# One pipeline of sixteen steps in the last attention, earlier entry to the PSUM banks, merged bias products, and spare products on TensorE

### What does this kernel compute?

```python
def ttt_filter(scores):
    int_scores = (jnp.abs(scores) * 1618.0).astype(jnp.int32)
    mod9 = int_scores % 9
    chaos = (mod9 == 0) | (mod9 == 3) | (mod9 == 6)
    return scores * jnp.where(chaos, PHI_INV, 1.0)
def qrt_damping(x):
    return jnp.sin(C1 * x) * jnp.exp(-(x * x) / PHI) + jnp.cos(C2 * x)
scores = jnp.einsum('bhqd,bhkd->bhqk', q, k) / jnp.sqrt(64)
attn = jax.nn.softmax(ttt_filter(scores), axis=-1)
attn = attn * qrt_damping(attn)
ctx = jnp.einsum('bhqk,bhkd->bhqd', attn, v)
return ctx @ Wo + bo
# around it: h = h + mamba, h + moe0, h + attn1, h + ffn1, h + attn2,
#            h + moe2, h + attn3 (above), h + moe3, each of layernorm(h)
```

### What does the change do?

Four things are changed. `attn3` makes all sixteen steps in one pipeline, then all sines and cosines; ScalarE makes all copies of turned weights, VectorE all whole turns and one evening out of three slots, and `frac` shares `e`'s memory. `attn3` and `ffn3` start products on the low banks before the shared ones are free, and signal the low banks earlier. The bias products of four tiles become one (in the mamba layer and in the first expert layer). `spare` makes products that nobody reads, at named places on TensorE. `TURNS` is fitted to the new counts in `attn3`.

```diff
+def spare(pe, w, bank, count):
+    for _ in range(count):
+        pe.matmul(bank[96:128, 0:256].rearrange("p (a b) -> p a b", a=2), w.ident[:, 0:32],
+                  w.ident[:, :].unsqueeze(1).broadcast_to([128, 2, 128]), start=True, stop=True)
...
# mamba, tensor (and with f0_bg before the gate products in ffn0)
+            pe.matmul(rows4(S), w.ones_row[:, 0:TP], per_tile(w.out_b), start=True, stop=False)
             for u in range(U):
-                o = S[0:TP, u * D:(u + 1) * D]
-                pe.matmul(o, w.ones_row[:, 0:TP], w.out_b[:, :], start=True, stop=False)
-                last = pe.matmul(o, y[:, g, u * TP:(u + 1) * TP], w.outT[:, :], start=False, stop=True)
+                last = pe.matmul(S[0:TP, u * D:(u + 1) * D], y[:, g, u * TP:(u + 1) * TP], w.outT[:, :],
+                                 start=False, stop=(u == U - 1))
...
         for g in range(GROUPS):
             pe.wait_ge(mix_read, GROUPS)
+            spare(pe, w, S, 2)
             pe.wait_ge(mixed, g + 1)
...
+            spare(pe, w, S, 1)          # before each group of fc2
...
+            spare(pe, w, ps[5], 2)      # ffn0, before each group of gates
...
# attn1, tensor
+        spare(pe, w, ps[4], 4)
         pe.wait_ge(feat_ready, 4 * GROUPS)
...
+            spare(pe, w, ps[4], 4 if b == NB - 1 else 1)
             pe.wait_ge(probs_ready, 4 * b + 4)
...
     def pe_turn_maxima(self, pe, blk, k):     # ffn1 and ffn2a
+        if k == 0:
+            spare(pe, self.w, self.w.psum[4], 4 if blk == self.blocks - 1 else 1)
         pe.wait_ge(self.max_ready, 2 * self.per * (blk + 1))
...
+        spare(pe, w, S, 2)                    # ffn1
         pe.wait_ge(sm.o_read, sm.halves)
...
+        spare(pe, w, ps[4], 4)                # ffn2a
         pe.wait_ge(rope_read, 2 * GROUPS)
...
+            spare(pe, w, S, 1 if g else 2)    # ffn2a, each group
             pe.wait_ge(sm.o_read, sm.halves)
...
# ffn3, tensor
+        layer.enter_low(pe)
+        for q in range(4):
+            hidden(q)
+            yield
         layer.enter_shared(pe)
...
+        act.wait_ge(hid_ready, 8 * GROUPS)    # ffn3, scalar
+        act.sem_inc(w.low_read, 1)
...
# attn3
-    STEPS = G * PAIRS
+    STEPS = BATCHES * PAIRS
...
-    e, z, frac, damp = (sb(n, [128, STEPS] + step) for n in ("e", "z", "frac", "damp"))
+    e, z, damp = (sb(n, [128, STEPS] + step) for n in ("e", "z", "damp"))
+    frac = e
...
         yield from head_tensor(pe, w, st, xn_ready, turned, xT_ready)
-        layer.enter_shared(pe)
-        layer.enter(pe)
+        layer.enter_low(pe)
...
-            if i == 2 or i == 3:
-                pe.wait_ge(q_ready, i - 1)
-                pe.wait_ge(k_ready, i - 1)
-            elif i >= 5:
+            if i in (3, 5, 6, 7):
                 pe.wait_ge(q_ready, i)
                 pe.wait_ge(k_ready, i)
+            elif i == 2:
+                layer.enter_shared(pe)
+                layer.enter(pe)
...
         def even_out(j):
-            i = j % STEPS
             dve.wait_ge(recip_ready, j + 1)
-            for m in range(SLOTS):
-                last = dve.tensor_scalar(e[:, i, m, :], e[:, i, m, :], total[:, i, m:m + 1], TURN, ALU.mult, ALU.mult)
-            last.then_inc(even_ready, 1)
+            dve.scalar_tensor_tensor(out=e[:, j, :, :], in0=e[:, j, :, :], scalar=TURN, in1=wide(total[:, j, :], SEQ),
+                                     op0=ALU.mult, op1=ALU.mult).then_inc(even_ready, 1)
...
         for i in range(STEPS):                # scalar, second phase
             sines(i)
             yield
             cosines(i)
             yield
+            if i % 2 == 0 and i < 3 * PAIRS:
+                values(2 + i // 2)
+                if i == 10:
+                    act.wait_ge(v_ready, 2 * BATCHES)
+                    act.sem_inc(w.low_read, 1)
+                yield
...
-        for i in range(STEPS + 4):
-            if i < STEPS:
-                exponentials(STEPS + i)
-                yield
...
-        for i in range(STEPS):
-            sines(STEPS + i)
-            yield
-            cosines(STEPS + i)
-            yield
```

More of the change, by code:

```diff
@@ L695, in bank, with rows4, per_tile @@
         return ps[ring[q % 2]][:, 0:COLS]
+    def rows4(bank):
+        return bank[0:TP, 0:U * D].rearrange("p (u n) -> p u n", u=U)
+    def per_tile(row):
+        return row[:, :].unsqueeze(1).broadcast_to([1, U, D])
     def decay_bank(q):
@@ L814, in tensor @@
         for g in range(GROUPS):
+            spare(pe, w, S, 1)
             if g:
                 pe.wait_ge(ffn_ready, g)
+            pe.matmul(rows4(S), w.ones_row[:, 0:TP], per_tile(w.fc2_b), start=True, stop=False)
             for u in range(U):
-                o = S[0:TP, u * D:(u + 1) * D]
                 for c in range(2):
-                    pe.matmul(o, hid[:, g, c, u * TP:(u + 1) * TP], w.fc2T[:, c, :], start=(c == 0), stop=False)
-                last = pe.matmul(o, w.ones_row[:, 0:TP], w.fc2_b[:, :], start=False, stop=True)
+                    last = pe.matmul(S[0:TP, u * D:(u + 1) * D], hid[:, g, c, u * TP:(u + 1) * TP], w.fc2T[:, c, :],
+                                     start=False, stop=(u == U - 1 and c == 1))
             last.then_inc(fc2_ps, 1)
@@ L1086, in find_first, with combine @@
         yield
-def combine(dve, w, st, gates, prod, y_ps, y_read, summed, h_ready, banks):
+def combine(dve, w, st, gates, prod, y_ps, y_read, summed, h_ready, banks, all_read):
     NT = GROUPS * U
@@ L1102, in combine @@
             if i == NT:
-                dve.sem_inc(w.low_read, 1)
-                dve.sem_inc(w.shared_read, 1)
+                for read in all_read:
+                    dve.sem_inc(read, 1)
             dve.tensor_reduce(st.xn[:, i - 1, :], prod[:, (i - 1) % 2, :, :].rearrange("p e n -> p n e"), X, ALU.add
@@ L1154, in tensor @@
             layer.enter_shared(pe)
+            spare(pe, w, ps[5], 2)
             pe.wait_ge(hid_ready, 2 * g + 2)
+            pe.matmul(ps[4 + g][0:TP, 0:U * 8].rearrange("p (u e) -> p u e", u=U), w.ones_row[:, 0:TP],
+                      w.f0_bg[:, :].unsqueeze(1).broadcast_to([1, U, 8]), start=True, stop=False)
             for u in range(U):
-                o = ps[4 + g][0:TP, u * 8:(u + 1) * 8]
                 for c in range(2):
-                    pe.matmul(o, hid[:, g, c, u * TP:(u + 1) * TP], w.f0_Wg[:, c, :], start=(c == 0), stop=False)
-                last = pe.matmul(o, w.ones_row[:, 0:TP], w.f0_bg[:, :], start=False, stop=True)
+                    last = pe.matmul(ps[4 + g][0:TP, u * 8:(u + 1) * 8], hid[:, g, c, u * TP:(u + 1) * TP],
+                                     w.f0_Wg[:, c, :], start=False, stop=(u == U - 1 and c == 1))
             last.then_inc(logit_ps, 1)
@@ L1239, in vector @@
         v_step.wait(dve)
-        yield from combine(dve, w, st, hot, prod, y_ps, y_read, summed, h_ready, Y_BANKS)
+        yield from combine(dve, w, st, hot, prod, y_ps, y_read, summed, h_ready, Y_BANKS,
+                           (w.low_read, w.shared_read))
         layer.leave(dve, "vector", h_ready, GROUPS)
@@ L1275, in tensor, with hidden @@
         yield from head_tensor(pe, w, st, xn_ready, turned, xT_ready)
+        layer.enter_low(pe)
+        def hidden(q):
+            g, e = q // 8, q % 8
+            pe.wait_ge(xT_ready, g + 1)
+            if q >= 4:
+                pe.wait_ge(hid_ready, q - 3)
+            pe.matmul(ps[q % 4][:, 0:COLS], w.f3_W1[:, e, :], xT[:, g, :], start=True, stop=True
+                      ).then_inc(h_ps, 1)
+        for q in range(4):
+            hidden(q)
+            yield
         layer.enter_shared(pe)
@@ L1283, in tensor @@
             yield
[L1284 to L1289, removed]
+        for q in range(4, 8 * GROUPS):
+            hidden(q)
             yield
@@ L1368, in vector @@
         v_step.wait(dve)
-        yield from combine(dve, w, st, hot, prod, y_ps, y_read, summed, h_ready, Y_BANKS)
+        yield from combine(dve, w, st, hot, prod, y_ps, y_read, summed, h_ready, Y_BANKS, (w.shared_read,))
         layer.leave(dve, "vector", h_ready, GROUPS)
@@ L2878, in scaled, with v_bank @@
         return ps[SCALED + j % 2][:, 0:SLOTS * SEQ]
[L2880 to L2888, removed]
     def q_bank(i):
-        return 6 if i >= 4 else 4 if i % 2 else 2
+        return 6 if i >= 4 else (0, 2, 4, 4)[i]
+    def v_bank(i):
+        return OTHER + i if i < 2 else (i - 2) % 4
     def flat(t, j):
@@ L2924, in values @@
         def values(i):
-            if i >= 2:
-                pe.wait_ge(v_ready, i - 1)
+            if i >= 6:
+                pe.wait_ge(v_ready, i - 3)
+            elif i >= 2:
+                pe.wait_ge(filtered, STEPS)
             else:
@@ L2945, in turn_scaled @@
             if j >= 2:
[L2946 to L2949, removed]
+                pe.wait_ge(z_ready, j - 1)
+            wide_rows = flat(e, j)
             for slot, at in enumerate((0, SEQ + REST, FIRST)):
```

(213 more changed lines are left out.)

53 lines of the change are left out of this document (13 added, 40 removed), and 6 rows, old and new, of the table TURNS.

### What did one profiled run look like?

One profiled execution on the slowest core, in us unless ns is written; L12 is line 12 of the kernel. 1 busy time (PEld: TensorE's weight loads), 2 busy tenths in 40 slices (PEclk: granted clock), 3 DMA queues, 4 the chain that ended last, 5 costly groups with the idle time before them and its releaser, 6 DMA issues.

```text
span 1102.8 us, 17660 instructions
## 1 busy us (share of the span) xinstructions
PE 877.5 (80%) x6344; PEld 522.0 (47%) x6344; DVE 772.4 (70%) x1886; ACT 458.8 (42%) x1001; POOL 156.4 (14%) x182
## 2 busy tenths in 40 slices
PE   3676678999887878879785877899988759766897
PEld 1233235634566656567363655433354325523465
DVE  7885785575677662794486557666697896978665
ACT  1662761211421215316342422232287774878432
POOL 1361361100000202002243420000000000000000
PEclk7797796588979889989697988698986556675599
DMA  7000000000000000000000000000000000000000
GB/s 229 29 1 1 0 1 0 1 0 1 1 1 2 1 2 3 1 2 2 1 1 0 1 2 1 1 1 1 1 1 1 1 1 1 1 0 1 1 8 7
DMA packets 3000, 8.54 MB, mean 8 GB/s; under 512 B 1593, under 2 KB 1593, under 8 KB 2721
## 3 DMA queue, kind: packets, MB, share of 16 engines
q1 hardware_dynamic: 2914, 7.41, 2.2%
HBM read 7.08 MB, written 0.34 MB: 7 GB/s over the span
## 4 chain that ended last, share of the span: by engine, by line
PE 44%; DVE 26%; ACT 8%; issue 6%; POOL 1%; DVEq 0%; ACTq 0%; POOLq 0%
PE banks L2723 3%; PE banks L1169 3%; PE banks L2742 3%; DVE ffn_maxima L1878 2%; PE banks L1656 2%; PE banks L1288 2%; PE banks L1938 2%; PE banks L1814 2%; DVE attn_damp L3283 2%; DVE attn_damp L3277 1%; DVE attn_e L3248 1%; DVE attn_frac L3265 1%; PE banks L1829 1%; ACT L3380 1%; DVE attn_probs L1551 1%
## 5 line engine op out<-in xcount | busy, mean ns | idle before, releaser
L599 POOL TENSOR_TENSOR sums<-sums,neg_half 82x4 f32<-82x4 f32 x44 | 44.7, 1028 | 591.3 <-DVE sums L556 591.3
L719 POOL TENSOR_TENSOR mamba_drive<-mamba_spread_b,mamba_dtx 128x328 f32<-128x328 f32 x64 | 56.6, 889 | 57.8 <-ACT mamba_spread_b L875 28.7
L1000 DVE TENSOR_TENSOR_SCAN mamba_state<-banks,mamba_drive 128x328 f32<-128x328 f32 x64 | 53.5, 836 | 11.9 <-issue 6.5
L784 PE MATMUL banks<-mamba_prod,p_embed 128*128 128x328 f32 x128 | 50.3, 479 | 4.3 <-DVE mamba_y L991 3.3
L2965 PE MATMUL banks<-attn_frac,attn_vals 100*64 100x164 f32 x128 | 26.1, 506 | 34.1 <-DVE attn_frac L3288 34.1
L1965 ACT ACTIVATE ffn_probs<-banks 82x984 f32<-82x984 f32 x32 | 30.7, 983 | 50.4 <-PE banks L1829 50.1
L3380 ACT ACT_TABLE_LOAD x27 | 34.6, 1283 | 29.6 <-DVE ffn_z L1215 12.5
L2781 ACT ACTIVATE ffn2b_act<-banks 128x328 f32<-128x328 f32 (+1 forms) x44 | 19.5, 444 | 59.3 <-PE banks L2723 59.3
L1656 PE MATMUL banks<-low,xT 128*82 128x512 f32 x64 | 34.7, 679 | 10.5 <-issue 8.6
L2800 DVE TENSOR_TENSOR ffn2b_hh<-ffn2b_act,banks 128x328 f32<-128x328 f32 (+1 forms) x44 | 21.7, 496 | 30.1 <-PE banks L2723 20.1
L2723 PE MATMUL banks<-ffn2a_x2T,p_rest 64*128 64x328 f32 (+1 forms) x176 | 41.3, 549 | 0.8 <-DVE ffn2b_hh L2800 0.5
(11 more groups left out here) (438 smaller groups left out, 2376.3 us busy)
## 6 DMA issues: line engine op xcount, KB each, us to landing
p_rest<-p_rest_dram SPq DMA_DIRECT2D x1, 2476.0 KB
low<-p_low_rest_dram SPq DMA_DIRECT2D x1, 1524.5 KB
patches<-p_patches_dram SPq DMA_DIRECT2D x3, 288.0 KB, 3.7
p_pairs<-p_pairs_dram SPq DMA_DIRECT2D x1, 514.0 KB
p_scan<-p_scan_dram SPq DMA_DIRECT2D x1, 419.5 KB
p_narrow_rest<-p_narrow_rest_dram SPq DMA_DIRECT2D x1, 381.0 KB
h<-p_text_dram SPq DMA_DIRECT2D x2, 164.0 KB
out_dram<-h SPq DMA_DIRECT2D x4, 82.0 KB
```

The lines of the kernel that those rows point to most:

```text
L599: pool.tensor_tensor(sums, sums, half, ALU.pow).then_inc(rstd_ready, 1)
L719: pool.tensor_tensor(drive[:, q % 3, :], spread_b[:, q % 3, :], dtx[:, g, :], ALU.mult).then_inc(drive_ready, 1)
L784: pe.matmul(S[:, 0:COLS], w.ident[:, :], prod[:, q % 3, :], start=(q % QG == 0), stop=(q % QG == QG - 1)).then_inc(y_sum, 1)
L1000: dve.tensor_tensor_scan(state[:, q % 3, :], decay_bank(q), drive[:, q % 3, :], 0.0, ALU.mult, ALU.add).then_inc(scanned, 1)
```

### How fast was the old version?

| | |
|---|---|
| PE (matmul) busy | 877.5 us, 80% |
| DVE (VectorE) busy | 772.4 us, 70% |
| ACT (ScalarE) busy | 458.8 us, 42% |
| chain that ended last | PE 44%, DVE 26%, ACT 8%, issue 6% |
| table loads of ACT (L3380) | 27 of 1283 ns |
| copies of turned weights on DVE (L3254), 840 to 1060 us | 12 of 670 ns |

### What did the forecast say?

Bound by VectorE where most edits are, by TensorE's products and hand-overs elsewhere. Gains of 14 (last attention), 9 (seams), 3 (spare products) and 1 (merged bias) sum to 27 us, giving 1096 us, range 1074 to 1117 us.

### Faster or slower?

New time over old: 0.9465, so faster.

The changed kernel took 1052.35 us (median of 4 runs, 1049.35 to 1057.6) against 1115.14 us before (4 runs, 1106.98 to 1130.39): ratio 0.9465, 95% interval 0.9357 to 0.9573. Executions of one kernel fall into a faster and a slower state; ratios here compare the faster ones alone and medians take all, so the two differ a little. The forecast was 1096 us. The two profiled spans are 1102.8 and 1047.6 us, 55.2 us apart.

What follows compares the result with a forecast made beforehand.

Steps and rivals of the forecast that it cites:

- spare products, put at +3 us net: On TensorE, mostly ahead of waits: some 90 products nobody reads win granted clock; gain less delays about 3 us.
- Merged bias products, put at 1 us: Bias products merged on TensorE were to add 1 us to the gain.
- 14 us for its work: Last attention, both streams: one pipeline saves a seam, two table loads and VectorE work; 18 us in all, 14 counted.
- 9 us for the seams: Entry by banks starts next products early: 4 us off at each of two seams, 1 to 2 at the last layer.
- The way to the other side: Most spare products outlast waits, 0.5 us each: 45 us lost against 24 gained, 1144 us; slower by over 2%: 0.07.

### Why was the prediction wrong?

**Main cause.** The kernel got 5.4% faster, and most of that came from the spare products and from the merged bias products on TensorE, not from the last attention, on which the forecast of 1096 us was built. The spare products worked by a higher granted clock, the merged ones mostly by a shorter chain after the scan. Taking only the spare products out of the changed kernel cost 34 us (1052.35 to 1086.24 us) and let the mean granted clock fall from 0.862 to 0.796. Making only the bias products for each tile again cost 36 us (1088.88 us). With both undone the kernel took 1102.53 us, and the kernel before 1115.18 us. The forecast named a gain of 27 us, from a median of 1122.98 us for the kernel before; the medians give 63 us, from 1115.14 us. So 8 of the 44 us by which it missed are the start, and the others its terms.

**The term that failed most: spare products, put at +3 us net.** It was argued that the clock of 0.82 to 0.88 in the first 700 us left some to win and that delays would eat most of it. (By stretches of 100 us it was 0.76 to 0.88, and 0.84 over all; single slices of the page go down to 0.5.) Measured: 34 us. Between the first attention and the last, the 435.6 us without them became 414.4 us, and the clock in them rose from 0.86 to 0.95, while TensorE's busy time fell by 9 us in spite of the added products. What was missed is a sum from rows that were at hand: the kernel before ran on a mean clock of 0.800 over 1102.8 us, that is 0.4 x 1102.8 = 441 us at the lower level, with TensorE on 44% of the chain. After the change it is 0.276 x 1047.6 = 289 us. The time at the lower level counts idle time too, so it says how much there is to look at, not what can be gained. The cost, the feared side, was real but smaller than the gain: the spare products stand on the chain that ended last with 2.7% of the span, 28 us, and the 34 us are net of that. After the scan the two sides cancel: the spare products took 8.0 us there, the clock rose from 0.63 to 0.87, and the stretch took 40.5 us with them and 40.1 us without. The changed kernel, TensorE's groups by line, 166.5 to 207 us:

```profile
L619 PE MATMUL banks<-p_embed 128*32 128x256 f32 x24 | 8.0, 448 | 0.5 <-ACT mamba_hid L921 0.5
```

That it is the clock and not the presence of instructions is shown by width: the same products with 32 columns in place of 256 left the long stretch at 435.6 us and 0.87. And the effect is local: with them only in the two later feed-forward layers that stretch was 416.7 us, though the first attention before it ran at 0.67. The Trainium skill says in "TensorE: Matmul & The Clock Gate", section "What's actually happening", that the array's clock is throttled by default and that activity releases it; the traces here agree in that stretch, with 0.86 to 0.87 without spare products and 0.94 to 0.96 with them. They don't agree everywhere: in the first attention of the kernel with neither spare nor merged products, TensorE was busy from 352 to 372 us without a gap and was granted 0.50, and there the measurement decides.

**Merged bias products, put at 1 us.** Measured 16 us without spare products (1102.53 to 1086.24 us) and 36 us with them. In the traces without spare products the stretch from the scan's end to the first expert products fell from 52.7 to 40.1 us at nearly the same clock, 0.58 and 0.63, and TensorE's busy time there from 46.8 to 34.9 us. So most of it is a shorter chain: nearly all of TensorE's work there stands in a row. One group of the second feed-forward product, at the lower clock, before and merged:

```profile
177.91 0.76 PE L820 MATMUL banks<-p_scan,mamba_hid 128*82 128x64 f32 x4
178.61 0.54 PE L821 MATMUL banks<-p_scan,ones_row 1*82 1x64 f32 x2
179.07 0.82 PE L820 MATMUL banks<-p_scan,mamba_hid 128*82 128x64 f32 x4
```

```profile
177.49 1.14 PE L832 MATMUL banks<-p_scan,ones_row 1*82 1x256 f32 x2 [0.47 <-ACT mamba_ffn L926]
178.56 2.50 PE L835 MATMUL banks<-p_scan,mamba_hid 128*82 128x64 f32 x16
```

A tile took 1.2 us, of which the bias product took 0.47, and four tiles 4.9 us. Merged, all four take 3.6 us: 1.07 for the bias and 2.5 for sixteen instructions (eight products) that were 0.19 us each and are 0.15 now that no bias product stands between them. There are four such groups in this stretch, some 5 us together, and two more each of the mixing product and of the gates. The prediction had priced the merging without adding up these groups.

**The two together give more than their sum.** Alone they bring 16 and 14 us over the kernel with neither, together 50 us. The traces put more than half of the excess in two places, of which one trace each is no strong proof. After the scan spare products alone made it longer (58.0 us, for 52.7 us with neither), while with the merging they cost nothing (40.5 us for 40.1 us). The first attention, which has no bias products merged, took 108.1 us with neither, 105.4 us with spare products alone, 98.9 us with the merging alone and 90.5 us with both. Spare products alone lengthen a chain that is still at the lower clock, 0.50 there from 178 to 188 us, while with both it is at 1.00 from 180 to 190 us. Why the first attention follows the merging was not tried, and stays open.

**The last attention, put at 14 us for its work and 9 us for the seams.** In size this was right in the trace, and in its parts half so. Alone, the rebuilt layer gave 19.5 us in the last attention of both streams and 4.2 us after it, 23.7 us for 23. VectorE's work fell by 9.3 us (203.48 to 194.16), as the passes of 0.302, 0.667 and 0.405 us had said. The seam did not fall: in the changed kernel, from the last application of one stream to the first scores of the next it is 13.3 us, for 12.9 us. TensorE was still weighing, 5.3 us past the start of the last application for 2.4 us before, and the next stream's first products stand behind that in its order. The rest came from idle time of VectorE inside the layer, 36.3 to 26.1 us, where half the table loads and a phase change had stood. By the medians of whole runs this part alone is worth only 12.6 us, and 7 us by the ratio of 0.9936. In the trace 21 us were lost in the first attention, whose code is the same, at a clock of 0.67 for 0.91; why, and whether it is more than spread, stays open.

**The way to the other side** (spare products that outlast their waits, 45 us lost) came about in part: 28 us of them are on the chain, and the clock gave back more.

### What carries over to other kernels?

Where the mean granted clock is well under 1 and TensorE leads the chain, price that first: (1 - clock) x 2 x span is the time at the lower level, idle time included, and it was 441 us here. The whole change took 152 us off it, and 55 us off the span. Products of 256 columns that nobody reads, ahead of the waits of a stretch, and merged bias products together gave 50 us, and each alone less than a third of that; so such changes are worth trying together. Compare such kernels by medians, and a stretch of a single trace only along with its clock.

### What was not expected of the hardware?

- The same code, the first attention, took 86.9 us in one trace and 108.1 and 108.4 us in two others, at clocks of 0.91 and 0.67. TensorE was busy for most of all three: from 352 to 372 us, in the kernel with the last attention alone, it was busy in every microsecond, mostly with products of 65 columns and some of 82 and 164, and was granted 0.50 throughout.

```profile
352.00:362.00 10.00, 10.00 (x90) 9.73 (x90) 5.83 (x12) 0.00 (x0) 0.00 (x0) 0.50 0.01 2
362.00:372.00 10.00, 10.00 (x90) 9.73 (x90) 5.83 (x12) 0.00 (x0) 0.00 (x0) 0.50 0.00 0
```

- The price of the lower level in that layer: 18 instructions took 2.78 us in place of 1.53 us.
- Between two runs of one kernel, 0.016 of mean clock went with 12 us of span (1114.0 us at 0.788, 1102.3 us at 0.804).
